# The first attention's opening: two batches of x loaded first, pieces in eight PSUM banks, rotary work on VectorE, semaphore counting shared among engines

## What was changed

The loading block issues only batches 0 and 1 of x, in two transfers, and doesn't wait for them; the other six batches are loaded by the attention block, behind the weights that the opening needs first. These are counted by a semaphore of their own (`firsts`), the rotary tables by another (`roped_in`), and the rest by `weights`, which is awaited later. VectorE waits only for x before the norms; TensorE and ScalarE wait for `firsts`. The pieces of the opening go round eight PSUM banks. VectorE does the rotary products, remainders and low parts of batch 0 and the first product of batch 1. The store that blanks the expert rows in DRAM (1 MB) is issued behind the first stack. GpSimd fills its constants behind the first roots. Clears are shared among five engines and priming among three, in both attention blocks. Three hunks of the same kind are left out below (the calls of `rest_of`, `spin` and `low_of` in the steady loop with their engine as a first argument, and a bank as a parameter of `values` and `piece`), as is the priming in layer 1's ScalarE and TensorE, which is that of layer 0.

```diff
@@ -56,9 +56,9 @@
     return ap.unsqueeze(axis).to_broadcast(shape[:axis] + [n] + shape[axis:])
 
 
-def prime(pool, signals):
+def prime(eng, signals):
     for s in signals:
-        pool.sem_inc(sem(s), s[2])
+        eng.sem_inc(sem(s), s[2])
 
 
 def clear(nc, semaphores):
@@ -66,8 +66,28 @@
     with nc.Block() as block:
         @block.gpsimd
         def _(pool):
-            for s in semaphores:
+            for s in semaphores[0::5]:
                 pool.sem_clear(s)
+
+        @block.scalar
+        def _(act):
+            for s in semaphores[1::5]:
+                act.sem_clear(s)
+
+        @block.vector
+        def _(dve):
+            for s in semaphores[2::5]:
+                dve.sem_clear(s)
+
+        @block.tensor
+        def _(pe):
+            for s in semaphores[3::5]:
+                pe.sem_clear(s)
+
+        @block.sync
+        def _(sp):
+            for s in semaphores[4::5]:
+                sp.sem_clear(s)
 
 
 def widen(ap, n):
@@ -123,8 +143,9 @@
     with nc.Block() as block:
         @block.sync
         def _(sp):
-            sp.dma_start(c["X"][:, :, :], ins["x"].rearrange("(n p) d -> p n d", p=P)).then_inc(loaded, 16)
-            sp.wait_ge(loaded, 16)
+            rows = ins["x"].rearrange("(n p) d -> p n d", p=P)
+            for n in range(2):
+                sp.dma_start(c["X"][:, n * T:(n + 1) * T, :], rows[:, n * T:(n + 1) * T, :]).then_inc(loaded, 16)
 
         @block.gpsimd
         def _(pool):
@@ -514,7 +535,9 @@
         PV = ctx.enter_context(nc.psum_tensor("a_PV", [P, S], F32))
         TB = ctx.enter_context(nc.psum_tensor("a_TB", [P, S], F32))
 
+        firsts, roped_in = flag("firsts"), flag("roped_in")
         weights, const, vmade = flag("weights"), flag("const"), flag("vmade")
+        loaded = c["loaded"]
         norm, tail_norm = norm_signals(sig, 2), norm_signals(lambda name, per: sig("t" + name, per), 1)
 
         turned, yT = sig("turned"), sig("yT")
@@ -570,7 +593,9 @@
 
         FIRST = [("turned", 1, 0)] + [("projected", 1, n) for n in range(4)] + [("v", 1, 0)]
         SECOND = [use for u in range(UNITS) for use in pieces(u, False, False, True, False)]
-        opening = dict(zip(FIRST + SECOND, [None] + FIRST + SECOND))
+        ROOMS = [PC, PV, TB, ST[:, 0, :], ST[:, 1, :]] + [FB[n][:, :] for n in range(BANKS)]
+        opening = dict(zip(FIRST + SECOND, [None] * len(ROOMS) + FIRST + SECOND))
+        bank_of = {use: ROOMS[k % len(ROOMS)] for k, use in enumerate(FIRST + SECOND)}
         LAST = [("r_turned", -2, 0), ("at", -1, 0), ("r_logits", -2, 0), ("wo", -1, 0), ("z", -1, 0)]
         LAST += [("hidden", -1, n) for n in range(FC)] + [("r_ranked", -2, 0), ("ffn", -1, 0), ("ffn", -1, 1)]
         LAST += [(kind, -1, 0) for kind in ("r_turned", "r_logits", "r_ranked")]
@@ -602,30 +627,52 @@
             b, q = next_quad(i, g, k)
             return b, [(UQ * q + n) * 2, (UQ * q + n) * 2 + 1]
 
-        block_weights = 16 * 17
+        block_weights, FIRSTS = 16 * 9, 8
+
+        def spin(eng, i, z):
+            for n in (2 * z, 2 * z + 1):
+                eng.wait_ge(*turn(lifted, i, n + 1))
+                eng.tensor_tensor(rot[:, z, n % 2, :], rot[:, z, n % 2, :], rope[:, n, :], ALU.mult
+                                   ).then_inc(sem(spun), 1)
+            eng.wait_ge(*turn(spun, i, 2 * z + 2))
+            eng.tensor_tensor(rot[:, z, 0, :], rot[:, z, 0, :], rot[:, z, 1, :], ALU.add
+                               ).then_inc(sem(summed), 1)
+
+        def rest_of(eng, i, z):
+            eng.wait_ge(*turn(high, i, z + 1))
+            eng.tensor_tensor(rot[:, z, 1, :], rot[:, z, 0, :], part[:, z, 0, :], ALU.subtract
+                               ).then_inc(sem(rest), 1)
+
+        def low_of(eng, i, z):
+            eng.wait_ge(*turn(mid, i, z + 1))
+            eng.tensor_tensor(part[:, z, 2, :], rot[:, z, 1, :], part[:, z, 1, :], ALU.subtract
+                               ).then_inc(sem(low), 1)
 
         ctx.callback(clear, nc, [sem(s) for s in signals] + flags)
         block = ctx.enter_context(nc.Block())
 
         @block.sync
         def _(sp):
-            for n, name in enumerate(["Wq", "Wqs", "Wk", "Wks", "Wv", "Wo"]):
-                sp.dma_start(W[:, n, :], ins[name]).then_inc(weights, 16)
+            sp.dma_start(cols[:, :], ins["acols"]).then_inc(firsts, 16)
+            for n, name in enumerate(["Wq", "Wqs", "Wk", "Wks"]):
+                sp.dma_start(W[:, n, :], ins[name]).then_inc(firsts, 16)
+            sp.dma_start(bo[:, :], ins["bo"].partition_broadcast(P)).then_inc(firsts, 16)
+            sp.dma_start(rope[:, :, :], ins["rope"].rearrange("c p s -> p c s")).then_inc(roped_in, 16)
+            sp.dma_start(W[:, 4, :], ins["Wv"]).then_inc(firsts, 16)
+            sp.dma_start(bv[:, :], ins["bv"].partition_broadcast(P)).then_inc(firsts, 16)
+            sp.wait_ge(const, 1)
+            sp.dma_start(KS[STACK:KR0, :, :], spread(one)).then_inc(weights, 16)
+            rows = ins["x"].rearrange("(n p) d -> p n d", p=P)
+            sp.dma_start(X[:, 2 * T:, :], rows[:, 2 * T:, :]).then_inc(weights, 16)
+            sp.dma_start(W[:, 5, :], ins["Wo"]).then_inc(weights, 16)
             sp.dma_start(W1[:, :], ins["aW1"]).then_inc(weights, 16)
             sp.dma_start(W2[:, :, :], ins["aW2"].rearrange("(c p) d -> p c d", p=P)).then_inc(weights, 16)
-            sp.dma_start(cols[:, :], ins["acols"]).then_inc(weights, 16)
             sp.dma_start(b1c[:, :], ins["ab1"]).then_inc(weights, 16)
-            sp.dma_start(rope[:, :, :], ins["rope"].rearrange("c p s -> p c s")).then_inc(weights, 16)
-            sp.dma_start(bv[:, :], ins["bv"].partition_broadcast(P)).then_inc(weights, 16)
-            sp.dma_start(bo[:, :], ins["bo"].partition_broadcast(P)).then_inc(weights, 16)
             sp.dma_start(b2[:, :], ins["ab2"].partition_broadcast(P)).then_inc(weights, 16)
             sp.dma_start(r.wr[:, :], ins["L0_wr"]).then_inc(weights, 16)
             sp.dma_start(r.br[:, :], ins["L0_br"].partition_broadcast(P)).then_inc(weights, 16)
-            sp.wait_ge(blanked, 2)
-            sp.dma_start(r.x_d.rearrange("(e r) c -> r e c", e=E0)[0:P], blank).then_inc(cleared, 16)
-            sp.wait_ge(const, 1)
-            sp.dma_start(KS[STACK:KR0, :, :], spread(one)).then_inc(weights, 16)
-            sp.wait_ge(weights, block_weights)
+            sp.wait_ge(firsts, 16 * FIRSTS)
+            sp.wait_ge(roped_in, 16)
 
             def hold():
                 sp.sem_inc(sem(passed), 1)
@@ -659,8 +706,12 @@
                                  less[QUAD * n:QUAD * n + QUAD, g % 2, :]).then_inc(sem(mstacked), 16)
 
             store_parts(0)
-            for g in range(NQ):
+            stack(0, 0)
+            sp.wait_ge(blanked, 2)
+            sp.dma_start(r.x_d.rearrange("(e r) c -> r e c", e=E0)[0:P], blank).then_inc(cleared, 16)
+            for g in range(1, NQ):
                 stack(0, g)
+            sp.wait_ge(weights, block_weights)
             stack_max(0, 0)
 
             def run(i, tail, n1, n2, routed, prev):
@@ -693,30 +744,8 @@
 
         @block.gpsimd
         def _(pool):
-            prime(pool, signals)
+            prime(pool, signals[0::3])
             pool.memset(one[:, :], 1.0).then_inc(const, 1)
-            r.blank(pool, blank, blanked)
-            r.constants(pool, r_made)
-            pool.wait_ge(weights, block_weights)
-
...
 
             def bias_tokens(i):
 
@@ -736,24 +765,24 @@
                 pool.tensor_tensor(xb, xb, XC[:, :, :], ALU.add).then_inc(sem(added), 1)
 
             norm_root(pool, c, norm, 0, 0)
+            norm_root(pool, c, norm, 0, 1)
+            pool.wait_ge(firsts, 16 * FIRSTS)
             bias_tokens(0)
-            norm_root(pool, c, norm, 0, 1)
-            for z in range(2):
-                spin(0, z)
-                rest_of(0, z)
-                low_of(0, z)
             norm_root(pool, c, norm, 1, 0)
+            r.blank(pool, blank, blanked)
+            r.constants(pool, r_made)
             bias_tokens(1)
             norm_root(pool, c, norm, 1, 1)
-            spin(1, 0)
+            pool.wait_ge(roped_in, 16)
+            pool.wait_ge(weights, block_weights)
 
             def run(i, tail, n1, n2, routed, prev):
                 if n1:
-                    rest_of(i + 1, 0)
-                    spin(i + 1, 1)
-                    low_of(i + 1, 0)
-                    rest_of(i + 1, 1)
-                    low_of(i + 1, 1)
+                    rest_of(pool, i + 1, 0)
+                    spin(pool, i + 1, 1)
+                    low_of(pool, i + 1, 0)
+                    rest_of(pool, i + 1, 1)
+                    low_of(pool, i + 1, 1)
                 if tail:
                     norm_root(pool, tail_c, tail_norm, i - 1, 0)
                     bias_more(i - 1)
@@ -781,9 +810,11 @@
 
         @block.scalar
         def _(act):
-            act.wait_ge(weights, block_weights)
-
-            def evacuate(use, i):
```

(60 more changed lines are left out.)

## The computation

```python
x = x + _L0_attn_ref(_layernorm(x), ...)   # the opening of this one is changed
x = x + _L0_ffn_ref(_layernorm(x), ...)
x = x + _L1_attn_ref(_layernorm(x), ...)
x = x + _L1_ffn_ref(_layernorm(x), ...)

def _L0_attn_ref(x, ...):
    x_norm = layer_norm(x, g1, beta1)      # so x is normalised twice
    q = (x_norm @ Wq + bq).reshape(B, S, H, hd).transpose(0, 2, 1, 3)
    k = (x_norm @ Wk + bk).reshape(B, S, H, hd).transpose(0, 2, 1, 3)
    v = (x_norm @ Wv + bv).reshape(B, S, H, hd).transpose(0, 2, 1, 3)
    q = apply_rope(q); k = apply_rope(k)
    q = q * (1.0 / jnp.sqrt(jnp.float32(hd)))
    attn = jax.nn.softmax(jnp.einsum('bhqd,bhkd->bhqk', q, k), axis=-1)
    ...
```

## The kernel as it stood

| | before |
|---|---|
| median of 3 runs | 1974.11 us |
| the profiled execution | 1974.48 us, span 1972.7 us |
| granted TensorE clock, mean over the span | 0.879 |
| busy, share of the span: PE, DVE, ACT, POOL | 76%, 64%, 46%, 37% |
| first transfer of weights issued | 11.27 us |
| PE busy from 0 to 40, 40 to 80, 80 to 120, 120 to 160 us | 1.09, 16.72, 37.58, 37.97 us |
| PE busy and granted clock from 200 to 650 us | 406.91 of 450 us, 0.90 |
| last scatter of rows in layer 0 attention, on POOL; first VectorE work of its experts | starts 776.40, lasts 0.96 us; 788.51 us |

### Profiler output for the unedited kernel

How to read it: one execution, slowest core, us unless ns; L and a number is a source line. 1 busy time by engine, 2 the same in 40 slices (tenths; PEclk the granted TensorE clock), 3 DMA queues, 4 the chain that set the end, 5 groups by cost and what they waited for, 6 DMA issues and landing times. The chain is left out here.

```text
span 1972.7 us, 37442 instructions
## 1 busy us (share of the span) xinstructions
PE 1499.2 (76%) x11726; PEld 974.7 (49%) x11726; DVE 1255.9 (64%) x3518; ACT 909.2 (46%) x1839; POOL 721.6 (37%) x806
## 2 busy tenths in 40 slices
PE   1599988889898861899236898898898978324993
PEld 0123433333333321899224676676666756224993
DVE  1477877677776621555526787887867865553555
ACT  0167746556465630466142554555545534002651
POOL 2313323424332113355263343434333400474552
PEclk9999988989888975899667999999999989556997
DMA  4211111111111050222424444444444340411225
GB/s 109 64 53 53 42 45 44 48 41 55 45 41 47 6 199 22 58 72 72 116 74 144 125 118 128 133 129 125 128 137 128 117 129 9 127 48 52 72 71 148
DMA packets 121617, 166.36 MB, mean 84 GB/s; under 512 B 21458, under 2 KB 94962, under 8 KB 120786
## 3 DMA queue, kind: packets, MB, share of 16 engines
q1 hardware_dynamic: 112530, 145.69, 25.5%
q0 software_dynamic: 8896, 18.30, 2.7%
HBM read 116.04 MB, written 47.60 MB: 83 GB/s over the span
## 5 line engine op out<-in xcount | busy, mean ns | idle before, releaser
L957 DVE TENSOR_REDUCE a_M<-a_F 128x1 f32<-128x512 f32 x512 | 327.1, 683 | 115.2 <-PE a_F L1135 92.8
L861 ACT ACTIVATE L_W<-a_ST 128x512 f32<-128x512 f32 x512 | 277.8, 596 | 148.2 <-PE a_ST L1176 126.2
L1762 ACT ACTIVATE c_PT<-c_ST 128x1024 f32<-128x1024 f32 x160 | 163.4, 1021 | 183.3 <-PE c_ST L2067 134.1
L1176 PE MATMUL a_ST<-L_W 74*128 74x512 bf16 x512 | 174.6, 411 | 12.9 <-issue 8.4
L1135 PE MATMUL a_F<-L_W 72*128 72x512 bf16 x512 | 172.7, 414 | 14.1 <-DVE a_M L957 14.0
L2066 PE MATMUL c_ST<-ident,c_SD 128*128 128x128 f32 x512 | 146.8, 287 | 7.7 <-ACT c_PT L1762 7.7
L1155 PE MATMUL a_PV<-L_W,a_V 128*32 128x512 f32 x1024 | 147.8, 652 | 1.0 <-ACT L_W L861 1.0
L2292 ACT ACTIVATE L_hT<-L_P,L_W1s 128x128 f32<-128x128 f32 x316 | 90.6, 369 | 98.8 <-issue 48.9
L1176 PEld LDWEIGHTS a_ST<-L_W 74*128 74x128 bf16 x512 | 43.8, 103 | 160.6 <-ACT L_W L861 111.4
L2280 POOL DMA_INDIRECT L_yd<-L_ys,L_di x79 | 85.7, 1085 | 90.7 <-issue 57.3
L1869 DVE TENSOR_TENSOR c_inc<-c_INC,c_table 128x512 f32<-128x512 f32 x128 | 87.5, 684 | 45.7 <-PE c_INC L2034 37.4
(11 more groups left out here) (408 smaller groups left out, 3685.3 us busy)
## 6 DMA issues: line engine op xcount, KB each, us to landing
c_QS<-c_q SPq DMA_DIRECT2D x32, 504.0 KB
c_QS<-c_rd SPq DMA_DIRECT2D x32, 378.0 KB
L_xg<-L_xd SPq DMA_DIRECT2D x150, 64.5 KB
L_W<-a_q SPq DMA_DIRECT2D x32, 288.0 KB
L_W<-a_k SPq DMA_DIRECT2D x96, 96.0 KB
c_KS<-c_k SPq DMA_DIRECT2D x96, 96.0 KB
L_W<-in_L_w SPq DMA_DIRECT2D x8, 1024.0 KB, 12.5
L_got<-L_yd SPq DMA_DIRECT2D x32, 256.0 KB, 4.5
```

The costliest lines, as they stand in the source:

```text
L861: act.activation(PT[:, j, kk, :], ST[:, kk, :], ACT.Exp).then_inc(sem(exped), 1)
L957: dve.tensor_reduce(M[:, t, h:h + 1], FB[n % BANKS][:, :], AX_X, ALU.max).then_inc(sem(maxed), 1)
L1176: pe.matmul(ST[:, kk, :], KS[0:KR0, h, kt * P:(kt + 1) * P], QS[0:KR0, h, :], start=True, stop=True).then_inc(sem(scored), 1)
L1762: act.activation(PT[:, j, :, :], ST[:, :, :], ACT.Exp).then_inc(sem(exped), 1)
```

## Measured

The edit saved 2.7% of the run time.

The changed kernel takes 1924.24 us (median of 10 runs, 1917.29 to 1929.98) against 1975.37 us of the kernel before (10 runs, 1970.59 to 1988.29): a ratio of 0.9731, 95% interval 0.9704 to 0.9757 (the two medians alone give 0.9741).

The account below looks back on a forecast made before the run. The opening was taken as bound by latency, one engine waiting for the next. 1974 less 37 (opening) and 11 (semaphore work) gave 1926; with 2 allowed for meeting transfers, 1928 us, range 1915 to 1944.

Parts of the forecast that it names:

- the opening's loss passes to the end: First attention's opening: TensorE stays near 37.97 of 40 us busy from 120 us on, so time lost earlier is lost for good.
- strongest way to a slower kernel: Blank store of 1 MB between stacks and lower granted clock in attention cost over 50 us, about 1986 us; slower 0.02.
- 25 us from the early start: Opening: x and first weights in by 12 us, norm chain from about 5, transposes at 13.5, some 25 us earlier.
- 12 us between transposes and logits: Opening: banks and VectorE's rotary work shorten the way from transposes to logits from 42.1 to 30 us, 12 less.
- 11 us from semaphore work: Both attention blocks: sharing gives about 3.5 us at layer 1's first root and about 4 per long clear, together 11.
- the two long clears: Semaphore clears, the first between layer 0's last scatter and 788.51 us: sharing should give about 4 us each.
- priming in layer 1: Layer 1's first root stands 4 us behind its statistics while GpSimd primes; about 3.5 us go.
- 2 less for transfers that meet: Allowance of 2 us against the gain, for transfers that now meet.

## Review

### Why the prediction was right, and where its steps were off

The prediction was 1928 us, in a range from 1915 to 1944; 1924.24 us was measured, a ratio of 0.9731 (0.9704 to 0.9757). The main cause is the opening of the first attention: its first logits (the first matmuls of queries with keys) run at 40.88 us instead of 80.74, and 39.9 of the 49.5 us between the two traced spans are there by then. The two long semaphore clears behind the attention blocks give 3.4 and 3.5 us more.

**That the opening's loss passes to the end.** The prediction held that whatever the opening loses is lost for good. Right, as far as the noise lets one see: when the changed kernel was made to wait for all loads again, its first logits moved 18.9 us later, its span grew by 17.9 us, and its ratio rose from 0.9731 to 0.9848, about 23 us (9 to 37 by the two intervals). The prediction's strongest way to a slower kernel was a store of 1 MB between the first stacks (q and k come back from DRAM stacked for the matmuls) and a lower granted clock. Neither cost anything there. The granted clock from 41 to 56 us was 0.56, against 1.00 in the matching stretch of the kernel before, but both kernels spend 9.66 us of VectorE on the first 16 maxima and 4.88 us on the next 8, and VectorE, not TensorE, sets that pace.

**25 us from the early start.** The prediction had the transposes (TensorE turning batch 0) 25 us earlier, as no engine waits for all loads. 24.5 measured: the norm statistics start at 4.93 us and the transposes at 14.12, where about 5 and 13.5 were said. The first weights were put at 12 us; the last of them landed at 14.1 and released the transposes, about 1.2 us after the norms were done. That last one is the bias of v, which the transposes don't use. With all loads awaited but the blanking store behind the first stack, the transposes stood at 33.85 us, so 19.7 us are the waits. The other 4.8 are the store of 1 MB that no longer stands ahead and the rest of the new order, which weren't tried apart.

**12 us between transposes and logits.** 15.3 measured; this is a mis-sized term. The prediction took each projection at 2.08 us, its duration before, with no eviction (ScalarE emptying the bank) between, and put the logits 30 us behind the transposes; they came at 26.8. Its low parts were done 16.5 us behind the transposes, and 14.4 was measured; from there to the logits it had 13.5 us, and 12.3 was measured. The projections of batch 0 started 1.86 and 1.71 us apart, then two ran in 2.59 us, and v took 1.05 instead of 2.08. Each piece is 512 columns of float32 under one bank's name, and with one bank it starts only after the last is evicted. "PSUM — Partial Sum Buffer" of the Trainium skill (Specifications) gives a bank 2 KiB per partition, or 512 float32 values. The rows agree: every projection writes 128x512 f32. With one bank put back alone the starts were 2.85 us apart, every piece took 2.08 us again, and the way from transposes to logits grew from 26.8 to 34.0 us.

Part of this is TensorE's clock level, read from the distance of starts, as the records' granted clock says 1.00 for these stretches with one bank and with eight. With one bank, gaps before each piece, v took 2.08 us. With eight, the first projections in a row still came 1.71 us apart, and v, behind them, took 1.05 us, which is half. "Trainium Architecture — The Big Picture" of the Trainium skill (What this means for kernel authors) says that TensorE runs at 1.2 or 2.4 GHz "depending on recent activity". The trace agrees in kind, by these 2.08 and 1.05 us. So banks paid in evictions hidden and in the clock level.

**What the 15.3 us are made of.** The prediction named banks and VectorE only, though it did put just the second norm behind the low parts, which is the new order. With one bank and the rotary work on GpSimd, and the rest of the change kept, the way was 35.9 us instead of 42.1: 6.2 us come from the order (batch 1's first norm ahead of the rotary work, products of q and k ahead of their remainders). VectorE instead of GpSimd gives 1.9 us with one bank (35.9 to 34.0) and 3.6 with eight (30.4 to 26.8), in part because the second root of batch 1 no longer stands behind the low parts on GpSimd. The banks give 5.5 us without VectorE and 7.3 with it. Each is worth more with the other. These are marks of one trace each; in the whole time no run separates them from the noise.

**11 us from semaphore work.** The prediction had 4 us for each of the two long clears and 3.5 for priming in layer 1 (setting semaphores to their start values). The clears gave 3.4 and 3.5 us; right in kind. A short clear, which it put at nothing, gave 1.0 more ahead of layer 1 (VectorE idle for 1.62 us there instead of 2.64). Priming gave none of its 3.5 us: this is the step that failed. The prediction saw that the first root waits 4 us for priming, and didn't ask for what the next step waits. The root came 3.4 us sooner, but the first products wait for that layer's weights and, behind them, for ScalarE with a table load of 1.28 us, and came 12.44 us behind the first statistics instead of 12.03. The last transfer into the weights' semaphore is issued 6.0 us behind the first statistics and releases VectorE at 943.61 us. Before, it was issued 4.9 us behind them, and GpSimd's last memset was the later release. With semaphore work back on GpSimd alone in the changed kernel, the products came 12.96 us behind the statistics, so over both pairs of kernels priming is worth between -0.4 and 0.5 us.

Sharing alone, in the kernel before, moved the first logits by 0.3 us and gave a ratio of 0.9973 (0.9947 to 0.9999). Taking it out of the changed kernel moved its logits by 0.3 us and gave 0.9788, 11 us more, with an interval (0.9742 to 0.9835) that overlaps the changed kernel's. So it is worth something like 5 to 11 us, and nearly none of it in the opening.

**What made up for it.** The prediction's sum was 46 us (37, and 11, less 2 for transfers that meet; the terms behind the 11 add up to 11.5), and the spans are 49.5 apart. The opening gave 3 more than said, priming 3.9 less, the long clears 1 less, and the 2 us taken off aren't seen beyond those 1.2 us of waiting for weights, which are inside the opening's gain. The rest, 3 us, lies in stretches that the prediction put at nothing, the last of them behind the second experts' start (282.8 to 279.8). That one was 282.8 and 285.4 us in the two traces with clears on GpSimd alone, and 277.0 to 283.4 in the six with shared clears, so it is left open how much of it is the change. The sum came near because these errors offset each other, which is luck.

### What to carry to other kernels

In an opening where engines wait for one another, lay out the chain and let each link wait for its own operands alone: the first use of a weight, not of all weights, sets when it must be in, and transfers that nobody waits for soon go behind. The changed kernel leaves about 1 us of this, as its transposes wait for the bias of v. A bank per piece took away the eviction between pieces, and the pieces behind the first ones in a row then ran at TensorE's higher level, which was part of its worth. A faster engine was worth more (3.6 us against 1.9) once the pieces came fast enough to queue at it. Before counting an operation that comes earlier as a gain, look for the next wait: here a root 3.4 us sooner met weights that landed no sooner than before.

### What the runs showed of the hardware

- TensorE stayed at its lower level until 123 us of a stretch (95.9 to 128.2 us, kernel before with semaphore work shared) in which it was busy for 32.23 of 32.30 us, while the records' granted clock said 1.00: pairs of 512 columns 0.85 us apart, against 0.44 us for such pairs at the higher level. The level rose at different points in two traces of the same matmuls (first at about 100 us in the kernel before, at 123 us in the other). In the eight traces the first batch took 41.9 to 42.7 us in four and 47.9 to 49.3 us in the other four.
- Near the start of layer 1 attention's stream on SyncE, one transfer took 1.41 to 1.73 us to issue, where the others take about 0.43, in five of the six kernels that share semaphore work (the second transfer in four of them, the fifth in one), and in neither of the two that don't. That put the last transfer of the weights 5.7 to 6.0 us behind the first statistics, against 4.9 us in the three kernels without it. In the sixth kernel that shares, which has no such transfer, the first products came 11.32 us behind the statistics, the soonest of all. So this seems to take back what priming gave; why it occurs was not tried.
